# A relation table written in two pieces of 1024 columns per block instead of four of 512

## The edit

The four pieces of 512 columns become two of 1024: one scaling copy reads two adjoining banks, one pair of DMAs stores 1024 columns, and the semaphores count pairs. TensorE signals after four matmuls instead of two. `stage` keeps its size; the matmuls and the bytes stay the same.

```diff
-        table_stored = [sem(f"table_stored{i}") for i in range(4)]
+        table_stored = [sem(f"table_stored{i}") for i in range(2)]
...
             for q in range(HI):
-                for c in range(4):
-                    sp.wait_ge(table_copied, 4 * q + c + 1)
+                for c in range(2):
+                    sp.wait_ge(table_copied, 2 * q + c + 1)
                     for f, t in NODES:
-                        sp.dma_start(tv[q * LO + f:q * LO + t, c * 512:(c + 1) * 512], stage[f:t, c, :]).then_inc(table_stored[c], 16)
+                        sp.dma_start(tv[q * LO + f:q * LO + t, c * 1024:(c + 1) * 1024], stage[f:t, 2 * c:2 * c + 2, :].rearrange("p c n -> p (c n)")).then_inc(table_stored[c], 16)
...
-                for c in range(4):
-                    act.wait_ge(table_product, 4 * q + c + 1)
+                for c in range(2):
+                    act.wait_ge(table_product, 2 * q + c + 1)
                     if q >= 1:
                         act.wait_ge(table_stored[c], 32 * q)
-                    act.activation(stage[0:LO, c, :], ps[0:LO, 3 + c, :], ACT.Copy, scale=scales[0:LO, 3:4]).then_inc(table_copied, 1)
+                    act.activation(stage[0:LO, 2 * c:2 * c + 2, :], ps[0:LO, 3 + 2 * c:5 + 2 * c, :], ACT.Copy, scale=scales[0:LO, 3:4]).then_inc(table_copied, 1)
...
                 for c in range(4):
-                    if q >= 1:
-                        pe.wait_ge(table_copied, 4 * (q - 1) + c + 1)
+                    if q >= 1 and c % 2 == 0:
+                        pe.wait_ge(table_copied, 2 * (q - 1) + c // 2 + 1)
                     for k in range(2):
                         last = pe.matmul(ps[0:LO, 3 + c, :], x1T[:, q % 2, 0:LO], rel16[:, k, c * 512:(c + 1) * 512], start=(k == 0), stop=(k == 1))
-                    last.then_inc(table_product, 1)
+                    if c % 2 == 1:
+                        last.then_inc(table_product, 1)
```

More of the change, by code:

```diff
@@ L643, in _ @@
             pe.wait_ge(self_added, HI)
-            pe.wait_ge(table_copied, 4 * HI)
+            pe.wait_ge(table_copied, 2 * HI)
             add_up_all(MSG)
```

## The program it belongs to

```python
x = _layernorm(x + _L0_gnn_ref(x, W, b, edge_index), axis=-1)
rel_weight = jnp.einsum('rb,bio->rio', coeff, basis)      # 32 x 64 x 64
src_feats = x[source_idx]
...
    mask = (edge_type == r).astype(jnp.float32)
    msg = src_feats @ rw * mask[:, None]
    return (out.at[target_idx].add(msg), None)
...
out = out / in_degree[:, None] + x @ self_weight + bias
x = _layernorm(x + out, axis=-1)
```

## The kernel as it stood

| what | value |
|---|---|
| measured, median of 3 runs (lowest to highest) | 1633.62 us (1632.23 to 1633.96) |
| the profiled execution's own time | 1634.4 us |
| its span | 1632.6 us |
| busy: TensorE / ScalarE / GpSimd / VectorE | 1089.3 / 1012.7 / 801.3 / 541.8 us |
| table stage: first to last start of a scaling copy (L458) | 485.5 to 592.8 us |
| chain that ended last: GpSimd gathers (L304) | 37% |
| of the same chain: stores of the table | 3% |

### Profiler output for the unedited kernel

How to read it: one execution, slowest core, us unless ns; L and a number is a source line. 1 busy time by engine, 2 the same in 40 slices (tenths; PEclk the granted TensorE clock), 3 DMA queues, 4 the chain that set the end, 5 groups by cost and what they waited for, 6 DMA issues and landing times.

```text
span 1632.6 us, 25667 instructions
## 1 busy us (share of the span) xinstructions
PE 1089.3 (67%) x5728; PEld 894.5 (55%) x5728; DVE 541.8 (33%) x1707; ACT 1012.7 (62%) x2406; POOL 801.3 (49%) x829
## 2 busy tenths in 40 slices
PE   4555555555588757777777777777777777777774
PEld 1311111111586636666666666666666666666663
DVE  7699999998566630000000000000000000000002
ACT  1599999999017655555555555555555555555552
POOL 7100000000000027777777777777777777777773
PEclk9799999999699975555555555555555555555555
DMA  3000000000207751111111111111111111111111
GB/s 75 2 0 0 0 0 0 0 0 0 33 19 240 231 152 27 26 27 26 27 26 26 27 27 26 27 26 26 27 26 26 27 26 27 27 26 27 27 26 32
DMA packets 53188, 57.75 MB, mean 35 GB/s; under 512 B 27031, under 2 KB 27034, under 8 KB 53090
## 3 DMA queue, kind: packets, MB, share of 16 engines
q0 software_dynamic: 25856, 26.53, 8.7%
q1 hardware_dynamic: 23969, 29.48, 6.3%
q10 hardware_dynamic: 3327, 1.31, 0.4%
HBM read 30.17 MB, written 26.92 MB: 35 GB/s over the span
## 4 chain that ended last, share of the span: by engine, by line
POOL 37%; issue 33%; ACT 12%; PE 5%; DVE 4%; DMA 4%; ACTq 2%; SPq 2%; POOLq 1%; DVEq 0%
POOL adj L304 37%; ACT u L369 6%; ACT away L369 3%; DMA table<-u 3%; PE ps L606 3%; SPq L262 2%; ACTq L369 1%; ACT u L458 1%; ACTq L367 1%; ACT u L375 1%; DVE adj L663 1%; PE ps L634 1%; POOLq L307 0%; DMA u<-adj 0%; DVE adj L685 0%
## 5 line engine op out<-in xcount | busy, mean ns | idle before, releaser
L570 PE MATMUL ps<-adj 128*125 128x64 f32 x3232 | 728.3, 418 | 295.2 <-DMA adj<-table,idx 295.2
L304 POOL DMA_INDIRECT adj<-table,idx x808 | 764.0, 946 | 247.5 <-issue 246.0
L570 PEld LDWEIGHTS ps<-adj 128*125 128x125 f32 x3232 | 693.8, 329 | 329.7 <-DMA adj<-table,idx 163.3
L791 DVE TENSOR_TENSOR adj<-adj,ps 125x128 f32 x202 | 58.2, 288 | 963.5 <-PE ps L570 963.5
L400 ACT ACTIVATE adj<-adj,key 128x250 f32<-128x250 f32 x808 | 340.0, 491 | 4.3
L549 PE MATMUL ps<-u 128*128 128x450 f16 x808 | 188.9, 355 | 150.7 <-ACT u L375 143.3
L395 ACT CAST idx<-rows 128x4 int32 (+1 forms) x202 | 39.5, 197 | 398.1 <-PE ps L570 394.0
L325 POOL IOTA adj<- 128x250 f32 x1 | 0.3, 347 | 545.7 <-DMA table<-u 545.7
L404 ACT ACTIVATE adj<-adj 128x1000 f32<-128x1000 f32 x202 | 209.4, 1037 | 29.2 <-ACT adj L400 9.2
L721 DVE TENSOR_SCALAR u<-iota_k,u 128x450 f16<-128x450 f16 x808 | 216.3, 332 | 7.8 <-PE ps L536 7.8
L549 PEld LDWEIGHTS ps<-u 128*128 128x128 f16 x808 | 65.7, 97 | 273.6 <-issue 223.2
(11 more groups left out here) (147 smaller groups left out, 328.6 us busy)
## 6 DMA issues: line engine op xcount, KB each, us to landing
table<-u SPq DMA_DIRECT2D x100, 224.0 KB
adj<-table,idx POOLq DMA_INDIRECT x808, 2.4
table<-u SPq DMA_DIRECT2D x100, 26.0 KB
u<-rel_dram SPq DMA_DIRECT2D x2, 512.0 KB, 6.0
xs<-in_x ACTq DMA_DIRECT2D x1, 700.0 KB
rel_dram<-adj SPq DMA_DIRECT2D x1, 512.0 KB, 3.8
adj<-in_L_gnn_basis ACTq DMA_DIRECT2D x1, 480.0 KB, 7.2
out<-adj SPq DMA_DIRECT2D x1, 364.0 KB
```

The source lines that it names most:

```text
L304: pool.indirect_dma_start(got[:, s, j, :], None, rows_of, bass.IndirectOffsetOnAxis(ap=idx[:, s, j:j + 1], axis=0)).then_inc(S.got[s], 16)
L570: last = pe.matmul(ps[0:LO, 2 * o + h, 0:D], oh2[:, o, j, h * LO:(h + 1) * LO], got[:, s, j, :], start=(j == 0), stop=(j == J - 1))
```

## Forecast, written ahead of the run

The prediction took the round trip of one staging piece (copy, issue of two DMAs, landing) to bound each block of the table stage. 0.65 us more for each of 25 blocks, about 16 us, gave 1650 us, range 1631 to 1664.

## Measured

The edit cost 0.63% of the run time.

The changed kernel takes 1645.44 us (median of 8 runs, 1642.37 to 1647.91), the kernel before 1633.19 us in the same comparison: a ratio of 1.0063, 95% interval 1.0041 to 1.0085. It is slower by about 0.6%, 12.3 us between the two medians.

The account below looks back on a forecast made before the run.

Parts of the forecast that it names:

- The main cause: Table stage: the round trip of one staging piece bounds a block; doubling what each trip carries adds about 16 us.
- The turn: Table stage, changed kernel: copy 1.1, issue 0.8, landing 3.1 to 3.5, handoff 0.1, together 5.1 to 5.5 us.
- the same turn: Table stage before: copy 0.69 us, issues 0.43 and 0.36, landing 2.68, with handoffs 4.3 us.
- The landing of 3.1 to 3.5 us: Stores of the table stage: 2.68 us until landing before, plus perhaps 0.4 to 0.8 us for twice the bytes.
- the sum of 16 us: Table stage: 0.65 us more per block times 25 blocks, about 16 us.
- One step: Table stage: SyncE's issues halve from about 3.2 to 1.6 us per block, ScalarE saves two fixed costs; neither ends last.
- The prediction's rival: Table stage: without SyncE's queue of eight issues, longer rows land in about 2.2 us, block 4.2, kernel 1628; faster 0.19.
- The rest: The gathers after the table stage, from about 597 us on, are untouched by the change.

## Afterwards

### Why the prediction was right

It forecast 1650 us (1631 to 1664), slower with a chance of 0.73; 1645.44 us was measured, against 1633.19 us before.

**The main cause, as forecast.** The staging buffer stayed the same size and was cut into two pieces instead of four. A piece is written again in the next block (the next 125 nodes), so a block can't be shorter than one whole turn of a piece: scaling copy, issue, landing. The change made the turn longer, and the stage that writes the table went from 107.3 to 118.9 us between its first and last copy. With twice the space, four pieces of 1024 columns in turn, the same copies and stores took 90.9 us, ScalarE never waited for a store, and the kernel fell to 1626.1 us. That run shows the cause. Two more show what it is not: with copies of 512 columns but stores of 1024 the kernel took 1645.0 us, so it is not the wide copy; with copies of 1024 and stores of 512 it took 1650.6 us, so shorter rows written to DRAM don't bring the time back, and in the traces rows of 4 KB kept the DMA engines no longer than rows of 2 KB (82.2 against 82.4 us of all 16).

**The turn was sized a little too long.** The prediction put 1.1 us of copy, 0.8 of issue, 3.1 to 3.5 until landing and 0.1 of handoff (from one engine's signal to the next one's start), 5.1 to 5.5 us. The trace has 1.11, 0.30, 3.39 (mean of 21 landings on the chain) and about 0.12, together 4.9, and the blocks came every 4.9 us: (605.35 - 487.55) / 24, from the second copies of the first and the last block. The copy was right. The issue was not: only the first of the two DMAs of a piece (112 nodes), 0.30 us, stands ahead of the landing as the trace counts it, and the issue of the second (13 nodes) lies within the landing. In the kernel before, the prediction made the same turn 4.3 us; the 0.43 us of issue in it was the second DMA of the piece ahead, and without it the turn at the end of the stage is about 3.9 us, less than the 4.4 us of a block. The Trainium skill, "ScalarE: Activation LUTs" in "Rules for kernel authors", gives about 0.3 us per operation and 0.83 ns per element, an estimate of 1.15 us for 1024; the trace agrees, with 1.114 us and a slope of (1114 - 687) / 512 = 0.83 ns per column.

**The size came out better than its working.** The landing of 3.1 to 3.5 us held the 3.39 us by two errors that cancel: it started from a single landing of 2.68 us where the mean on the chain was 3.09, and added 0.4 to 0.8 us where 0.30 came. And the sum of 16 us took 0.65 us per block without saying from where; the prediction's own turn, 5.1 to 5.5 us against 4.4 us per block before, gives 0.7 to 1.1 us, 18 to 28 us in all. The stage grew by 11.6 us, about 0.48 us per block. That 1650 us lies so near is in part luck.

**One step failed.** The prediction said that neither the issues saved nor the fixed costs of ScalarE end last. SyncE's issues did: on the chain of waits they took 26.0 us of the table stage before and 7.7 after, because the issues of other pieces often stood in a line ahead of the one that the next copy waited for. On the chain that gain was more than used up: landings rose by 24.8 us (21 instead of 15, each 0.3 us longer) and copies by 12.9 us. In time the saved issues were worth less than 18.3 us: with copies of 1024 columns, but stores of 512 and so all eight issues, the kernel took 1650.6 us against 1645.4, about 5 us more. It fits that a turn longer by 0.73 us (copy 0.43, landing 0.30) lengthened a block by only 0.48, though no run separates that share. The prediction's rival, by which the kernel gets faster because SyncE's queue of issues shortens, had named this; it needed landings of 2.2 us, and the mean was 3.39.

**Twice the bytes did not land twice as late.** On the chains a landing took 3.09 us in the mean for pieces of 512 columns and 3.39 us for 1024; the shortest took 2.16 and 2.77 us. If those 0.61 us are what the bytes of 512 columns cost, about 1.55 us of a landing do not depend on its bytes (an estimate, 2.16 - 0.61); how much of the rest is waiting for other pieces' transfers, these runs don't separate. So a turn here could not be made much shorter by small pieces; more pieces hid it (eight of 512 columns in turn: 1629.4 us). The Trainium skill, "DMA: Bandwidth & Descriptors" in "Anatomy of one DMA — SWDGE (gpsimd) path", describes a DMA on that path as about 2.0 us plus the bytes at 436 GB/s, an estimate of 3.2 us for 512,000 bytes. The stores here go by SyncE's queue, another path, and the trace has 2.77 us for the shortest and 3.39 us for the mean of 21.

**The rest was untouched, as forecast.** The gathers that follow the table stage were forecast to take as long as before: they started 12.86 us later, and the whole span grew by 13.3 us.

### What to carry to other kernels

When a staging buffer of fixed size is cut into fewer and larger pieces, add up one turn of a piece (copy, the issues ahead of the landing, landing, handoff) and set it beside the time until that piece is wanted again; if the turn is longer, the stage takes on the turn's time, whatever is saved in issues and fixed costs. Look for space before looking for larger transfers: with twice the pieces both forms gained here, and only then the wide one was ahead. The number of instructions or issues that fall away says little until the wait that ends last is named.

### What the hardware showed that was not expected

Rows of 4 KB were no cheaper for the DMA engines than rows of 2 KB. The stores' queue over the table stage (packets, MB, share of 16 engines), in the kernel before (484 to 597 us), in the changed one (484 to 610 us) and with four wide pieces (484 to 587 us):

```profile
q1 hardware_dynamic: 15400, 25.61, 72.9%
```

```profile
q1 hardware_dynamic: 7700, 25.61, 65.2%
```

```profile
q1 hardware_dynamic: 7700, 25.61, 79.0%
```

Half the packets, and the same work: 0.729 x 113 = 82.4 us, 0.652 x 126 = 82.2 us and 0.790 x 103 = 81.4 us of all 16 engines. The lower share after is idle time of the engines, not better transfers.
